# One-hot row searches on TensorE in place of some indirect row gathers in two edge stages of a four-layer graph network

**Trace summary.** How to read it: one execution, slowest core, us unless ns; L and a number is a source line. 1 busy time by engine, 2 the same in 40 slices (tenths; PEclk the granted TensorE clock), 3 DMA queues, 4 the chain that set the end, 5 groups by cost and what they waited for, 6 DMA issues and landing times. The chain is left out here.

```text
span 12742.7 us, 117881 instructions
## 1 busy us (share of the span) xinstructions
PE 2970.5 (23%) x12074; PEld 2055.6 (16%) x12074; DVE 6179.3 (48%) x21579; ACT 1252.9 (10%) x3613; POOL 9537.5 (75%) x9956
## 2 busy tenths in 40 slices
PE   2000011111100640000000000013545545545455
PEld 2000011111100320000000000012333333333334
DVE  8877477777743432222222222224555555555555
ACT  3111111111111330000000000000101001011001
POOL 7777777777777767777777777777777777777776
PEclk6555555555555775555555555555555555555556
DMA  6444444444444432222222222222222222222221
GB/s 168 120 118 116 115 127 117 118 116 118 116 119 115 127 120 74 66 66 74 66 70 66 66 66 72 68 52 55 68 67 67 67 68 67 67 67 67 67 67 49
DMA packets 766546, 1107.81 MB, mean 87 GB/s; under 512 B 277264, under 2 KB 383263, under 8 KB 765038
## 3 DMA queue, kind: packets, MB, share of 16 engines
q0 software_dynamic: 328208, 302.76, 12.8%
q1 hardware_dynamic: 257781, 569.91, 12.3%
q10 hardware_dynamic: 179944, 229.99, 6.1%
HBM read 548.77 MB, written 553.01 MB: 86 GB/s over the span
## 5 line engine op out<-in xcount | busy, mean ns | idle before, releaser
L137 POOL DMA_INDIRECT g<-in_edge_attr,idxs x3072 | 2955.4, 962 | 938.3 <-issue 857.1
L137 POOL DMA_INDIRECT yg<-ytab,idx x3077 | 2911.6, 946 | 949.4 <-issue 920.1
L137 POOL DMA_INDIRECT msg<-Y,idx x3025 | 2874.0, 950 | 984.8 <-issue 923.5
L1600 DVE SCALAR_TENSOR_TENSOR run<-run,same,msg 128x64 f32<-128x64 f32 x3125 | 891.0, 285 | 2910.9 <-DMA msg<-Y,idx 2803.4
L611 DVE SCALAR_TENSOR_TENSOR run<-run,sameD 128x80 f32<-128x80 f32 x3072 | 907.9, 296 | 1324.3 <-DMA g<-in_edge_attr,idxs 882.5
L2023 DVE SCALAR_TENSOR_TENSOR run<-run,same,ps 128x32 f32<-128x32 f32 x3125 | 774.7, 248 | 1584.1 <-PE ps L1917 1428.7
L1156 PE MATMUL ps<-tail,before 128*128 128x64 f32 (+2 forms) x10 | 2.8, 421 | 4456.5 <-PEq L1470 3811.3
L1901 PE MATMUL ps<-ident,zx 128*128 128x128 f32 x1564 | 524.8, 439 | 1460.6 <-DMA yg<-ytab,idx 1430.5
L2006 DVE SCALAR_TENSOR_TENSOR zx<-zx,same,zs 128x32 f32<-128x32 f32 x3124 | 793.4, 254 | 135.3 <-DVE anew L1989 28.6
L615 DVE SCALAR_TENSOR_TENSOR runS<-runS,sameS,g 128x64 f32<-128x64 f32 x3072 | 852.4, 277 | 0.1
L1000 PE MATMUL ps<-hot 128*98 128x128 bf16 x3072 | 373.1, 315 | 1816.3 <-DVE hot L718 1816.3
(11 more groups left out here) (356 smaller groups left out, 5893.0 us busy)
## 6 DMA issues: line engine op xcount, KB each, us to landing
R<-run SPq DMA_DIRECT2D x390, 320.0 KB, 2.3
msg<-Y ACTq DMA_DIRECT2D x6400, 0.2 KB
msg<-Y SPq DMA_DIRECT2D x6400, 0.2 KB
R<-run SPq DMA_DIRECT2D x195, 512.0 KB, 3.0
R<-run SPq DMA_DIRECT2D x124, 800.0 KB, 5.3
v<-in_edge_attr ACTq DMA_DIRECT2D x384, 256.0 KB
yg<-ytab SPq DMA_DIRECT2D x6144, 0.1 KB
RA<-runS SPq DMA_DIRECT2D x256, 256.0 KB, 2.9
```

The lines of the kernel that those rows point to most:

```text
L137: eng.indirect_dma_start(out=out, out_offset=None, in_=table, in_offset=bass.IndirectOffsetOnAxis(ap=index, axis=0)).then_inc(sem, 16)
L1600: ins_ = v.scalar_tensor_tensor(out=run[:, q, t, :], in0=prev, scalar=same[:, q, t:t + 1], in1=msg[:, q, t, :], op0=ALU.mult, op1=ALU.add)
```

**Old kernel.**

- time, median of 3 runs: 12749.02 us (12747.56 to 12751.22)
- profiled execution's own time: 12744.54 us
- its span in the profile: 12742.7 us
- GpSimd busy: 9537.5 us, 75% of the span
- VectorE busy: 6179.3 us, 48%
- TensorE matmuls busy: 2970.5 us, 23%
- ScalarE busy: 1252.9 us, 10%

**Computes.**

```python
# third layer (relational): 16 relations, feat is [12500, 64], weight [16, 64, 64]
h_src = feat[src]
for r in range(16):
    mask = etypes == r
    msg = msg + h_src * mask[:, None] @ weight[r]
out = segment_sum(msg, dst, num_segments=12500)

# fourth layer: x is [12500, 64], edge_attr [400000, 32]
row, col = edge_index                       # src, dst
m = concatenate([x[row], x[col], edge_attr], axis=1)
h = maximum(m @ W1 + b1, 0); h = maximum(h @ W2 + b2, 0); h = h @ W3 + b3
agg_mean, agg_max = segment mean and segment maximum of h over col
o = concatenate([x, agg_mean, agg_max, u[batch]], axis=1)
o = maximum(o @ W4 + b4, 0); o = maximum(o @ W5 + b5, 0)
x = layernorm(x + o @ W6 + b6)
```

**Patch.** In the relational stage the tiles 6 and 18 of each slot of 25, and in the last edge stage tile 4 of each slot of 16, are no longer gathered. The node table itself (X, or ytab loaded to SBUF) is cut once into three bf16 parts that add up to the float32 values. A node's number is split into a partition (or key) and a place within it. For each such tile the 128 keys are spread by a matmul with the identity, VectorE compares them with 14 x 128 places to a one-hot tile, 14 x 3 bf16 matmuls gather seven candidate rows per edge into PSUM, and VectorE picks one of the seven by a mask and a sum. In the relational stage the row is then transposed, multiplied by all 16 relations' weights in two float32 matmuls of 512 columns, and one of the 16 results is picked by a mask and a sum. The work of successive tiles is staggered over the engines by tables of offsets (`ahead`, `after`): in the relational stage VectorE does two such steps before a slot's run sums, in the last stage one between the spreading of z and the aggregation. There the transposes of the edge features now use one PSUM bank instead of two, the bank that comes free holding the search. Semaphores `got` and `added` of the first stage are allocated for the whole kernel.

```diff
+HOT2 = (6, 18)
+HOTS = len(HOT2)
+HN, HB2 = 14, 7
+HOT3 = 4
...
+        parts_x = [sb(f"x_part{i}", [P, NB * D], BF16) for i in range(3)]
+        seq_i, place_i = sb("seq_i", [P, RELS], I32), sb("place_i", [P, HN], I32)
+        seq, place = sb("seq2", [P, RELS]), sb("place2", [P, HN])
+        hot_src, hot_key, hot_in, hot_rel = (sb(f"hot_{s}", [P, NS2 * CHUNKS2, HOTS]) for s in ("src", "key", "in", "rel"))
+        key = sb("key2", [P, 1])
+        hot = sb("hot2", [P, HOTS, HN, P], BF16)
+        mask, rmask = sb("mask2", [P, HB2]), sb("rmask2", [P, RELS])
+        picked, rows_x = sb("picked2", [P, HB2, D]), sb("rows_x", [P, HOTS, D])
+        rows_xT, by_rel = sb("rows_xT", [D, HOTS * P]), sb("by_rel2", [P, RELS, D])
...
+        def ahead(c, q, u, m):
+
+            n = HOTS * q + u + m
+            return c + n // (HOTS * NS2), n % (HOTS * NS2) // HOTS, n % HOTS
+
...
-                    if t == ROW_AT2 and q in BY_ROW:
+                    if t in HOT2 or t == ROW_AT2 and q in BY_ROW:
...
+            def find(c, q, u):
+                pe.wait_ge(hot_ready, tile(c, q, u) + 1)
+                for i in range(HN):
+                    for part in parts_x:
+                        last = nc.tensor.matmul(psX[:, u, :], hot[:, u, i, :], part[:, i * HB2 * D:(i + 1) * HB2 * D],
+                                                start=i == 0 and part is parts_x[0], stop=i == HN - 1 and part is parts_x[2])
+                last.then_inc(x_found, 1)
+
+            def spread_key(c, q, u):
+                pe.wait_ge(keyed, tile(c, q, u) + 1)
+                nc.tensor.matmul(psK, key[:, 0:1].to_broadcast([P, P]), k.ident[:, :], start=True, stop=True)                    .then_inc(key_spread, 1)
+
+            def turn(c, q, u):
+                hold(pe, x_ready, tile(c, q, u) + 1, k.passed)
+                nc.tensor.transpose(psT[:, u * P:(u + 1) * P], rows_x[:, u, :], k.ident[:, :]).then_inc(x_turned, 1)
+
+            def relate(c, q, u):
+                pe.wait_ge(xT_ready, tile(c, q, u) + 1)
+                for a in range(0, RELS * D, 512):
+                    last = nc.tensor.matmul(psW[:, u * RELS * D + a:u * RELS * D + a + 512], rows_xT[:, u * P:(u + 1) * P],
+                                            W[:, a:a + 512], start=True, stop=True)
+                last.then_inc(rels_made, 1)
+
+            def step(c, q, u):
+                for work, m in ((find, 0), (spread_key, 2), (turn, -1), (relate, -2)):
+                    if within(*ahead(c, q, u, m)):
+                        work(*ahead(c, q, u, m))
+
+            def slot(c, q):
+                step(*ahead(c, q, 0, 4))
+                step(*ahead(c, q, 0, 5))
+
...
+            def next_key(c, q, u):
+                copy_at(v, key[:, :], hot_key[:, bass.ds(NS2 * c + q, 1), u]).then_inc(keyed, 1)
+
+            def one_hots(c, q, u):
+                v.wait_ge(key_spread, tile(c, q, u) + 1)
+                v.tensor_tensor(hot[:, u], over(psK, 1, HN), over(place[:, :], 2, P), ALU.is_equal).then_inc(hot_ready, 1)
+
+            def pick(c, q, u):
+                s.done(v.tensor_tensor(mask[:, :], seq[:, 0:HB2], hot_in[:, bass.ds(NS2 * c + q, 1), u].to_broadcast([P, HB2]),
+                                       ALU.is_equal))
+                v.wait_ge(x_found, tile(c, q, u) + 1)
+                s.wait(s.n)
+                s.link(v.tensor_tensor(picked[:, :, :], psX[:, u, :].rearrange("p (b f) -> p b f", f=D), over(mask[:, :], 2, D),
+                                       ALU.mult))
+                v.tensor_reduce(rows_x[:, u, :], picked[:, :, :].rearrange("p b f -> p f b"), AX.X, ALU.add).then_inc(x_ready, 1)
+
+            def keep_turned(c, q, u):
+                v.wait_ge(x_turned, tile(c, q, u) + 1)
+                v.tensor_copy(rows_xT[:, u * P:(u + 1) * P], psT[:, u * P:(u + 1) * P]).then_inc(xT_ready, 1)
+
+            def pick_rel(c, q, u):
+                s.done(v.tensor_tensor(rmask[:, :], seq[:, :], hot_rel[:, bass.ds(NS2 * c + q, 1), u].to_broadcast([P, RELS]),
+                                       ALU.is_equal))
+                v.wait_ge(rels_made, tile(c, q, u) + 1)
+                s.wait(s.n)
+                s.link(v.tensor_tensor(by_rel[:, :, :], psW[:, u * RELS * D:(u + 1) * RELS * D].rearrange("p (r f) -> p r f", f=D),
+                                       over(rmask[:, :], 2, D), ALU.mult))
+                s.link(v.tensor_reduce(msg[:, q, HOT2[u], :], by_rel[:, :, :].rearrange("p r f -> p f r"), AX.X, ALU.add))
+
+            def step(c, q, u):
+                for work, m in ((keep_turned, -2), (pick, -1), (one_hots, 1), (next_key, 2), (pick_rel, -3)):
+                    if within(*ahead(c, q, u, m)):
+                        work(*ahead(c, q, u, m))
+
...
+                s.link(v.tensor_copy(parts_x[0][:, :], Xf))
+                s.link(v.tensor_tensor(rest, Xf, parts_x[0][:, :], ALU.subtract))
+                s.link(v.tensor_copy(parts_x[1][:, :], rest))
+                v.tensor_tensor(parts_x[2][:, :], rest, parts_x[1][:, :], ALU.subtract).then_inc(parts_done, 1)
+                v.wait_ge(parts_done, 1)
+                one_hots(0, 0, 0)
+                next_key(0, 0, 1)
+                for m in range(3):
+                    step(*ahead(0, 0, 0, m))
+
             def slot(c, q, part):
+                step(*ahead(c, q, 0, 3))
+                step(*ahead(c, q, 0, 4))
+                scan(c, q, part)
...
+        psK, psP = k.ps[:, 1, 0:P], k.ps[:, 1, 2 * P:2 * P + HB2 * MSG]
...
-            return k.ps[:, LANES * stage + q % LANES, 0:W]
+            return k.ps[:, LANES * stage + (q % LANES if stage else 0), 0:W]
...
+            sp.dma_start(ysb[:, :], k.ytab.rearrange("(p b) f -> p (b f)", p=P)).then_inc(y_loaded, 16)
...
-                    if by_rows(c, q) and t == ROW_AT3:
+                    if within(c, q) and t == HOT3 or by_rows(c, q) and t == ROW_AT3:
...
-                if behind:
-                    pe.wait_ge(turned_c, n + 1 - LANES)
+                if lags(c, q, 1):
+                    pe.wait_ge(turned_c, n)
...
+                        if within(c, q):
+                            pe.wait_ge(y_picked, n + 1)
...
+            def spread_key(c, q):
+                pe.wait_ge(keyed, NS3 * c + q + 1)
+                nc.tensor.matmul(psK, key[:, 0:1].to_broadcast([P, P]), k.ident[:, :], start=True, stop=True)\
+                    .then_inc(key_spread, 1)
+
+            def find(c, q):
+                pe.wait_ge(hot_ready, NS3 * c + q + 1)
+                for i in range(HN):
+                    for part in parts_y:
+                        last = nc.tensor.matmul(psP, hot[:, i, :], part[:, i * HB2 * MSG:(i + 1) * HB2 * MSG],
+                                                start=i == 0 and part is parts_y[0], stop=i == HN - 1 and part is parts_y[2])
+                last.then_inc(y_found, 1)
+
             def body(c):
                 for q in range(NS3):
                     slot(c, q, SL3)
-
...
+                    for work, m in ((spread_key, 3), (find, 2)):
+                        if within(*after(c, q, m)):
+                            work(*after(c, q, m))
...
+            def next_key(c, q):
+                copy_at(v, key[:, :], hot_key[:, bass.ds(NS3 * c + q, 1)]).then_inc(keyed, 1)
+
+            def one_hots(c, q):
+                v.wait_ge(key_spread, NS3 * c + q + 1)
+                v.tensor_tensor(hot[:, :, :], over(psK, 1, HN), over(place[:, :], 2, P), ALU.is_equal).then_inc(hot_ready, 1)
+
+            def pick(c, q):
+                s.done(v.tensor_tensor(mask[:, :], seq[:, :], hot_in[:, bass.ds(NS3 * c + q, 1)].to_broadcast([P, HB2]), ALU.is_equal))
+                v.wait_ge(y_found, NS3 * c + q + 1)
+                s.wait(s.n)
+                s.link(v.tensor_tensor(picked[:, :, :], psP.rearrange("p (b f) -> p b f", f=MSG), over(mask[:, :], 2, MSG), ALU.mult))
+                v.tensor_reduce(yg[:, q, HOT3 * MSG:(HOT3 + 1) * MSG], picked[:, :, :].rearrange("p b f -> p f b"), AX.X, ALU.add)\
+                    .then_inc(y_picked, 1)
...
+                    for work, m in ((pick, 1), (one_hots, 2), (next_key, 3)):
+                        if within(*after(c, q, m)):
+                            work(*after(c, q, m))
                     aggregate(c, q, SL3)
```

More of the change, by code:

```diff
@@ L416, in edges_01 @@
                             [Xf[:, 2 * CA + h * CA // 2:2 * CA + (h + 1) * CA // 2] for h in range(2)], ctx)
-        loaded, got, stored80, storedS = ([sem(f"{s}{q}") for q in range(NQ)]
-                                          for s in ("loaded", "got", "stored80_", "storedS"))
-        added = [sem(f"added{q}") for q in range(NTAB)]
+        loaded, stored80, storedS = ([sem(f"{s}{q}") for q in range(NQ)] for s in ("loaded", "stored80_", "storedS"))
+        got, added = k.left_got, k.added
         l_srcB, l_left, l_rest, l_dst, tabs_zero, settled, consts, wzero = (
@@ L1482, in edges_2 @@
         stored = [sem(f"stored2_{q}") for q in range(NS2)]
```

(141 more changed lines are left out.)

**Predicted.** GpSimd's issue of gathers was taken to bound both stages. Removing 250 x 1.27 + 192 x 1.25, about 555 us, with 15 us allowed for losses, led to 12,210 us, range 12,180 to 12,340.

**Outcome.** The kernel now needs 4.2% less time.

The changed kernel takes 12219.62 us (median of 4 runs, 12198.11 to 12223.65) against 12750.12 us (12747.56 to 12751.75) for the kernel before on the same chip: a ratio of 0.9581, 95% interval 0.9564 to 0.9597, or 530 us less. The profiled execution took 12198.11 us, with a span of 12196.4 us.

The account below looks back on a forecast made before the run.

Parts of the forecast that it names:

- the issue of 442 gathers: Both stages: removing 250 relational and 192 last-stage gathers, at 1.27 and 1.25 us each, saves about 555 us.
- the upper clock: TensorE, both stages: expected at 2.4 GHz; staying at 1.2 GHz, the strongest way to slower, gives near 15,000 us; slower 0.05.
- TensorE's share: Relational stage: matmuls of a slot take 45 us at 1.2 GHz or 23 at 2.4, against about 28 us of gathers.
- VectorE's load: Per slot: some 21 us in the relational stage; in the last stage 3.5 us more, staying near 16 us.
- TensorE's wait for gathered rows: Last stage, per slot: of 6.74 us, 5.5 remain; the search takes 9 us at 1.2 GHz, 4.5 at 2.4.
- the allowance for losses: Whole kernel: 15 us allowed for losses.
- The preparation: Each stage: perhaps 50 to 100 us, hidden behind the ring buffer's 75 to 140 us of gathers ahead.

**Why the prediction was right.**

The gain was predicted as the issue of 442 gathers. (A gather is one indirect DMA that fetches a tile of 128 rows; a slot is a ring buffer's 25 tiles in the relational stage and 16 in the last.) The kernel is held in both stages by GpSimd, which issues one indirect DMA every 1.25 us; the change takes 250 of 3,025 and 192 of 3,077 away, which was put at 555 us (its terms add up to 557.5). With the tiles neither gathered nor searched the kernel took 552.8 us less than the kernel before on the same chip. With the search made in both, it took 550.8 us less without these gathers than with them. This is the main cause of the measured outcome: 442 issues of 1.25 us on the engine that sets the end.

That the clock of TensorE rises from 0.50 to 0.87 in the relational stage is no source of the gain. With all gathers kept and the search made beside them the clock was 0.84 and the kernel 25.4 us slower than the one before; with neither it was 0.50, and the kernel was the fastest of all.

The prediction made the upper clock a condition of the gain: TensorE's share was put at 23 us of a slot at the upper clock and 45 at the lower, beside a period of 28 us for a slot's 22 gathers. Measured, TensorE was busy 2,586 of 3,000 us, 24 us of a slot. With the search matmuls doubled a slot took 36.2 us at a clock of 1.00; the added 84 matmuls at 0.192 us each (3,497.7 us busy for 18,223) are 16.1 of it, so TensorE's work of a slot with its two searches made once comes to about 20 us at the full clock, by estimate. Twice that, 40 us at the lower clock, would exceed the 28; no kernel was run in which the clock stayed low, so that the gain hangs on it is worked out and not shown. The sum of the condition was sound, but that the clock would come was expected on thin ground: in the rows from before, the same matmul of the last stage took 2.05 us in one slot and 1.10 in the next, and the mean clock there was 0.55. TensorE still stops: it waited 403.7 us of those 3,000 for VectorE's keys for the second next tile, in gaps of at most 7.8 us. After one such gap, of 4.17 us, the weights' matmuls of a tile took 3.77 us (granted clock 0.54 from 6,025.4 to 6,029.8 us), where they took 1.98 us right behind a search.

VectorE's load was predicted as 21 us of a slot in the relational stage and 16 in the last; by the busy times it was 21.3 (2,287 of 3,000 us, times 28.0) and 14.1 (2,170 of 2,900, times 18.8). TensorE's wait for gathered rows in the last stage shrank, from 1,092 us in 147 waits to 434 in 145 (9,000 to 11,900 us), 3.0 us each, and did not vanish: the search fits into the slack there.

The term that was mis-sized is the allowance for losses, 15 us. The preparation was looked at as a delay of the first run sums, and as such it does hide: they begin at 4,697.8 us, 69 us behind the first gather, within the 140 us that five slots of gathers take. What was missed is that it also holds GpSimd itself. While VectorE made the bf16 parts from SBUF to SBUF, three gathers of each stage took 2.3 to 9.9 us instead of 0.94, 25.7 us more in all. Beside the kernel without search on the same chip the changed kernel takes 27.5 us more. With the parts of the relational stage made from a copy in PSUM none of its gathers was over 1.2 us, and the kernel was 17.2 us faster than with the parts made in SBUF. So nearly the whole price of 442 searches is four passes over a table at the start of each stage, shown by a run for the relational stage and read from the trace for the last one. The searches themselves took, in the relational stage, some 7 us of VectorE ((2,287 - 766) of 3,000 us, beside the kernel without them) and 12 us of TensorE each, and hid. The loss is 11 to 13 us above its allowance, which about accounts for the 10 us by which the measured median of 12,220 us lies above the forecast of 12,210.

The Trainium skill, in "SBUF — State Buffer", section "Who interferes with whom", says that casts and copies from SBUF to SBUF can take a port pair that VectorE and GpSimd share, and block the other for the whole instruction; the gather that ends 0.12 us behind a cast of 3.42 us agrees. The same section says that a tensor_tensor with both inputs in SBUF contends only with GpSimd's reads, and that a probe did not see it stall DMAs. Against the probe, a gather that began 0.39 us into a subtraction of 6.69 us took 7.12 us here and ended 0.82 us behind it, so such a subtraction does hold an indirect DMA's issue. With the rule itself the trace agrees: a gather that had waited out a cast of the last stage ran its last 0.78 us under the next subtraction and was not held. A gather has its row numbers (`idx`) in SBUF; that it is their reading that the subtraction holds fits all six gathers, but no run shows it apart.

**What to carry to other kernels.**

Where an engine that issues indirect DMAs sets the end, each issue moved to engines with room is worth its full period, as long as each of them stays below the new period; count the busy time of a slot at both levels of TensorE's clock. Look for what the added work does to the issuing engine itself, not only for what it delays: long VectorE casts from SBUF to SBUF, and subtractions with both inputs there, stopped GpSimd here, while passes with an input in PSUM and sums with a single input did not, though these sums too go from SBUF to SBUF. A kernel that keeps the old work beside the new one, and one that does neither, tell gain and price apart.

**What was not expected of the hardware.**

Besides the held gathers: a gather's own issue has more than one level. Its median was 947 ns in the profile of the kernel before (12744.54 us) and 944 ns in all later profiles, in every kernel. The kernel before took 12,750 us on one occasion and 12,723 us on another, and the changed kernel 12198.11 to 12223.65 us within four executions. Three ns in the 9,174 edge gathers of the kernel before (3,072, 3,025 and 3,077) are 27.5 us, which is the size of these differences; no profile was taken of the kernel before at 12,723 us, so this is worked out and not shown. It is why differences of 20 us are read here only between kernels that ran side by side on one chip.
